# One decoder layer on one core: queries and keys stored in DRAM by batch, packed adapters, new instruction orders

**Trace summary.** One profiled execution on the slowest core, in us unless ns is written; L12 is line 12 of the kernel. 1 busy time (PEld: TensorE's weight loads), 2 busy tenths in 40 slices (PEclk: granted clock), 3 DMA queues, 4 the chain that ended last, 5 costly groups with the idle time before them and its releaser, 6 DMA issues.

```text
span 737.2 us, 17715 instructions
## 1 busy us (share of the span) xinstructions
PE 663.7 (90%) x6421; PEld 415.0 (56%) x6421; DVE 547.6 (74%) x1033; ACT 487.7 (66%) x1236; POOL 440.9 (60%) x488
## 2 busy tenths in 40 slices
PE   0699999999999998999899899999899898888987
PEld 0355555556666655666565566666566655544543
DVE  4897878688489668839766873995687787779764
ACT  2764675468767765875776677677376898865632
POOL 1244348346857675675667557667555679968930
PEclk9999999999999999999999999999999999999999
DMA  7658675442690355138035513503523320200113
GB/s 210 220 169 216 171 203 162 111 113 51 106 184 14 81 126 94 32 92 151 27 82 131 88 36 84 137 12 86 132 80 77 89 90 30 87 1 23 38 30 118
DMA packets 82987, 73.43 MB, mean 100 GB/s; under 512 B 46101, under 2 KB 71957, under 8 KB 82902
## 3 DMA queue, kind: packets, MB, share of 16 engines
q1 hardware_dynamic: 82140, 71.86, 39.9%
...
## 4 chain that ended last, share of the span: by engine, by line
PE 58%; DVE 15%; POOL 6%; SPq 6%; issue 5%; DMA 5%; ACT 4%; POOLq 0%; ACTq 0%; DVEq 0%
PE b_ps L67 43%; DVE b_mx L1145 4%; PE b_ps L1469 3%; DMA b_cst<-in_ctx 3%; PE b_ps L1485 2%; SPq L568 2%; PE b_ps L1497 2%; DVE b_wrow L1153 2%; SPq L560 2%; DMA b_late<-in_w_wq 2%; POOL b_late L724 2%; PE b_ps L1545 1%; POOL k_ch L780 1%; PE b_ps L1499 1%; PE b_ps L1522 1%
## 5 line engine op out<-in xcount | busy, mean ns | idle before, releaser
L724 POOL TENSOR_TENSOR b_late<-b_late 128x300 f16<-128x300 f32 x256 | 197.7, 796 | 118.1 <-ACT b_late L898 117.5
L67 PE MATMUL b_ps<-k_xWkv,k_ch 128*128 128x512 f16 (+1 forms) x576 | 132.2, 379 | 0.0
...
L1145 DVE TENSOR_REDUCE b_mx<-b_ps 100x1 f32<-100x722 f32 x128 | 115.2, 900 | 18.4 <-PE b_ps L1469 17.4
L895 ACT ACTIVATE b_late<-b_ps 128x300 f32<-128x300 f32 x256 | 110.4, 431 | 18.4 <-PE b_ps L1485 15.7
L898 ACT ACTIVATE b_late<-b_ps 128x300 f16<-128x300 f32 x256 | 112.6, 440 | 3.0 <-PE b_ps L1497 2.1
L719 POOL TENSOR_TENSOR k_ch<-b_cst,k_ch 128x361 f16<-128x361 f32 x64 | 61.3, 962 | 78.9 <-ACT k_ch L861 78.9
L67 PEld LDWEIGHTS b_ps<-k_ch,k_xWkv 128*128 128x128 f16 x768 | 73.4, 98 | 42.4 <-DVE b_keys L1132 1.9
...
L1469 PE MATMUL b_ps<-b_late 96*128 96x361 f16 x256 | 61.6, 322 | 17.4 <-DVE b_mx L1145 17.2
...
L1485 PE MATMUL b_ps<-b_late 128*128 128x100 f16 x768 | 55.3, 209 | 3.3 <-ACT b_late L886 1.2
L869 ACT ACTIVATE b_keys<-b_ps,cols 128x361 f16<-128x361 f32 x64 | 36.1, 566 | 31.7 <-PE b_ps L67 31.5
...
L1485 PEld LDWEIGHTS b_ps<-b_late 128*128 128x128 f16 x768 | 43.8, 99 | 13.7 <-DVE b_keys L1132 1.2
...
...
...
## 6 DMA issues: line engine op xcount, KB each, us to landing
b_late<-b_keys SPq DMA_DIRECT2D x192, 90.2 KB, 2.2
...
b_self<-q SPq DMA_DIRECT2D x24, 100.0 KB, 4.5
b_self<-k SPq DMA_DIRECT2D x24, 100.0 KB, 4.6
b_late<-b_q SPq DMA_DIRECT2D x96, 25.0 KB, 1.9
...
```

The source lines that it names most:

```text
L67: mm = pe.matmul(out, stationary(a, c), moving(b, c), start=(start and i == 0), stop=(stop and i == len(steps) - 1))
L724: pool.tensor_tensor(pl[:, arg % 2, half, 0:T], p32[:, (2 * H * n + 2 * arg + t) % 3], ph[:, arg % 2, half, 0:T], ALU.subtract).then_inc(s ...
L895: act.activation(p32[:, (2 * H * n + 2 * arg + t) % 3], src, ACT.Exp, scale=SC).then_inc(s_p32, 1)
L1145: dve.tensor_reduce(mx[:, arg:arg + 1], ps[0:T, MX:MX + 2, 0:SH], AX.XY, ALU.max).then_inc(mx_done, 1)
```

**Starting point.**

| what | value |
|---|---|
| median of 3 runs | 742.02 us (738.89 to 742.75) |
| profiled execution, its own time | 739.0 us |
| its span in the profile | 737.2 us |
| mean granted TensorE clock | 0.991 |
| TensorE matmul busy | 663.7 us (90%) |
| VectorE busy | 547.6 us (74%) |
| ScalarE busy | 487.7 us (66%) |
| GpSimd busy | 440.9 us (60%) |
| DMA packets, under 512 bytes | 82,987, 46,101 |

**Task.**

```python
def _L0_attn_ref(x, wq, bq, wk, bk, wv, bv, wg, bg, wo, bo, wd, bd, gamma, beta):
    Q, K, V = (proj(wq, bq), proj(wk, bk), proj(wv, bv))       # 16 heads of 32
    Q, K = (rope(Q), rope(K))                                  # x1, x2 = t[..., ::2], t[..., 1::2]
    scores = jnp.einsum('bhqd,bhkd->bhqk', Q, K) / scale
    scores = scores + pos_diff[None, None] * log_decay[:, :, None, None]
    attn = jax.nn.softmax(scores, axis=-1)
    out = jnp.einsum('bhqk,bhkd->bqhd', attn, V)
    ...                                                        # normalised per batch and head (on), gate = silu(x @ wg.T + bg)
    return gate * on @ wo.T + bo

def _L0_xattn_ref(query, key, value, Wq, bq, Wk, bk, Wv, bv, Wo, bo):
    ...                                                        # 100 queries on 722 context tokens, 16 heads
    return out @ Wo.T + bo

def _L0_ffn_ref(x, W_base, b_base, W_enc, b_enc, W_dec, b_dec, W_down, b_down, W_up, b_up, connected_idx):
    base = jnp.einsum('btd,de->bte', x, W_base) + b_base
    h = jax.nn.relu(jnp.einsum('btd,ndh->nbth', x, W_enc) + b_enc[:, None, None, :])
    recon = jnp.einsum('nbth,nhd->nbtd', h, W_dec) + b_dec[:, None, None, :]
    losses = jnp.mean((recon - x[None]) ** 2, axis=(2, 3))
    adp = connected_idx[jnp.argmin(losses, axis=0)]
    mid = jax.nn.relu(jnp.einsum('btd,bdr->btr', x, W_down[adp]) + b_down[adp][:, None, :])
    return base + jnp.einsum('btr,brd->btd', mid, W_up[adp]) + b_up[adp][:, None, :]

x = x + _L0_attn_ref(_layernorm(x), ...)
x = x + _L0_xattn_ref(_layernorm(x), ctx_1024, ctx_1024, ...)
x = x + _L0_ffn_ref(_layernorm(x), ...)
```

**Patch.** The queries and keys lie in DRAM by batch, then plane, then feature, with the features so ordered that the heads of one feature stand side by side; a load reads 8 heads x 100 tokens in a row (1600 bytes) where it read 200 bytes, and a store writes 200 bytes in a row where it wrote 800. Four stores take the place of two. The tiles q1 and k1 lose the 28 columns of padding behind each head. The loads of the self attention and the key and query stacks become tasks of their own (ss0 to ss2, kst0 to kst5, qs0 to qs3) that SyncE's list places one by one. The adapter's biases are packed behind its two matrices, so that an adapter is two transfers and not five; the first four wait for the last output product of the cross attention. The lists of all five engines are new.

```diff
 ORDER = {
     "SP": """
-        c0 c1 sscore3 smean c2 c3 c4 kst0 c5 nproj sgate c6 c7 kst1 tproj sout3
+        c0 c1 smean c2 c3 ss0 ss1 kst0 kst1 c4 ss2 kst2 qs0 c5 qs1 qs2 sgate c6 qs3 c7 sout3 kst3 kst4 tproj kst5
     """.split(),
...
-NAD, ADAPTER_DMAS = 4, 5
+NAD, ADAPTER_DMAS = 4, 2
...
-        q1 = view(own, 0, (P, H, P), F16)
-        k1 = view(own, 4096, (P, H, P), F16)
+
+        q1 = view(own, 0, (P, H * T + P - T), F16)
+        k1 = view(own, 4096, (P, H * T + P - T), F16)
...
-            def key_stack(pair):
-
-                for g in range(3):
-                    for r in range(HPC):
-                        sp.dma_start(kst[HD * g:HD * (g + 1), 2 * HPC * pair + r:2 * HPC * (pair + 1):HPC, 0:S],
-                                     keys[HD * r:HD * (r + 1), 2 * pair:2 * pair + 2, KPLANES[g], :]).then_inc(s_kst[pair], 16)
-
-            def self_stacks(n):
+            def key_stack(pair, g):
+                for r in range(HPC):
+                    sp.dma_start(kst[HD * g:HD * (g + 1), 2 * HPC * pair + r:2 * HPC * (pair + 1):HPC, 0:S],
+                                 keys[HD * r:HD * (r + 1), 2 * pair:2 * pair + 2, KPLANES[g], :]).then_inc(s_kst[pair], 16)
+
+            def self_stack(n, g):
                 for i in range(2):
-                    sp.wait_ge(a_qout[i], 16 * len(QK) // (2 if n < HALF else 1))
-                for g in range(3):
-                    for stack, src, planes, s in ((q1, d["q1"], QPLANES, s_self[0]), (k1, d["k1"], KPLANES, s_self[1])):
-                        sp.dma_start(stack[HD * g:HD * (g + 1), :, 0:T],
-                                     src[planes[g], :, bass.ds(n * T, T)].rearrange("(h w) t -> w h t", w=HD)).then_inc(s, 16)
+                    sp.wait_ge(a_qout[i], 32 * len(QK) // (2 if n < HALF else 1))
+                for stack, src, planes, s in ((q1, d["q1"], QPLANES, s_self[0]), (k1, d["k1"], KPLANES, s_self[1])):
+                    sp.dma_start(stack[HD * g:HD * (g + 1), 0:H * T].rearrange("w (j x) -> w j x", j=2),
+                                 src[n, planes[g]].rearrange("(j w h) t -> w j (h t)", j=2, w=HD)).then_inc(s, 16)
...
                     for pl_ in range(2):
-                        sp.dma_start((d["q1"], d["k1"])[w][pl_, 2 * P * j:2 * P * (j + 1), hf * NT:(hf + 1) * NT]
-                                     .rearrange("(p a) t -> p a t", a=2), qhl[:, arg % 2, pl_]).then_inc(a_qout[arg % 2], 16)
+                        for a in range(2):
+                            to = (d["q1"], d["k1"])[w][HALF * hf:HALF * (hf + 1), pl_, P * (2 * j + a):P * (2 * j + a + 1)]
+                            sp.dma_start(to.rearrange("n p t -> p n t"), qhl[:, arg % 2, pl_, a].rearrange("p (n t) -> p n t", t=T)
+                                         ).then_inc(a_qout[arg % 2], 16)
...
-                elif task == "nproj":
+                elif task == "qs":
...
-                    for r in range(HPC):
-                        for g in range(3):
-                            sp.dma_start(qst[HD * g:HD * (g + 1), n % 2, r:H:HPC, 0:T],
-                                         q2[HD * r:HD * (r + 1), QPLANES[g], :, :]).then_inc(s_qst[r], 16)
+                    for g in range(3):
+                        sp.dma_start(qst[HD * g:HD * (g + 1), n % 2, arg:H:HPC, 0:T],
+                                     q2[HD * arg:HD * (arg + 1), QPLANES[g], :, :]).then_inc(s_qst[arg], 16)
...
                     if n < NAD:
-                        sp.wait_ge(st_ready, ST_AT["S", H - 1, B - 1] + 2)
+
+                        sp.wait_ge(pv_done, H * B)
...
-                    for dst, src in ((wd32[k], d["w"]["down"]), (wu32[k][0:R], d["w"]["up"]), (bdn[:, k], d["b_down"])):
+                    for dst, src in ((wd32[k], d["w"]["down"]), (wu32[k], d["w"]["up"])):
                         sp.dma_start(dst, src[a]).then_inc(s_ad[k], 16)
-                    sp.dma_start(wu32[k][R:R + 1], d["b_up"][bass.ds(a, 1), :]).then_inc(s_ad[k], 16)
-                    sp.dma_start(wu32[k][R + 1:R2], d["rows"][7:8, :]).then_inc(s_ad[k], 16)
...
-                elif (task, arg) == ("sscore", NG - 1):
-                    sp.wait_ge(pj_ready, ready_of(task, arg, n))
-                    self_stacks(n + 1)
+                elif task == "ss":
+                    sp.wait_ge(pj_ready, ready_of("sscore", NG - 1, n))
+                    self_stack(n + 1, arg)
...
-                        mm = pe.matmul(ps[:, bank, j * T:(j + 1) * T], q1[0:96, h, :], k1[0:96, h, 0:T],
+                        mm = pe.matmul(ps[:, bank, j * T:(j + 1) * T], q1[0:96, T * h:T * h + P], k1[0:96, T * h:T * (h + 1)],
                                        start=True, stop=True)
...
-    return dict(q1=mk("q1", (2, E, TOK), F16), k1=mk("k1", (2, E, TOK), F16), v1=mk("v1", (TOK, H * VW), F16),
+    return dict(q1=mk("q1", (B, 2, E, T), F16), k1=mk("k1", (B, 2, E, T), F16), v1=mk("v1", (TOK, H * VW), F16),
```

More of the change, by code:

```diff
@@ L80 @@
     "PE": """
-        M0 sscore0 smean sscore1 sscore2 M1 k0 sscore3 M2 v0 M3 k1 M4 W0 k2 svar S0 k3 M5 strans0 k4 O0 S1 M6 k5 M7 k6 M8
-        S2 strans1 M9 W1 sturn O1 sout0 strans2 M10 S3 sproj S4 O2 M11 O3 S5 k7 M12 sout1 W2 O4 strans3 M13 S6 O5 nturn S7
-        v1 M14 O6 S8 S9 O7 M15 nproj O8 S10 v2 W3 S11 O9 v3 sout2 S12 sout3 O10 O11 S13 v4 S14 ttrans O12 v5 S15 O13 tproj
+        M0 smean sscore0 sscore1 sscore2 M1 k0 M2 v0 M3 sscore3 k1 M4 W0 k2 svar S0 k3 M5 strans0 k4 O0 S1 M6 k5 M7 k6 M8
+        S2 strans1 O1 W1 M9 sturn strans2 sout0 M10 S3 sproj S4 O2 S5 O3 M11 k7 M12 sout1 W2 strans3 O4 O5 S6 M13 nturn S7
+        v1 M14 O6 S8 S9 M15 O7 nproj O8 S10 v2 O9 S11 W3 v3 sout2 S12 O10 sout3 O11 S13 v4 S14 O12 ttrans v5 S15 O13 tproj
         O14 O15
@@ L119 @@
-        O14.0 O15.0
+        gn0.0 gn1.0 gn2.0 gn3.0 gn4.0 Q0.0 gn5.0 gn6.0 Q1.0 Q2.0 gn7.0 V0.0 Q3.0 dp0.0 V1.0 G0.0 Q4.0 k0.0 G1.0 k1.0 Q5.0
+        dp1.0 G2.0 sscore0.0 sscore1.0 Q6.0 sscore2.0 G3.0 sscore3.0 Q7.0 strans0.0 strans1.0 V2.0 V3.0 sout0.0 strans2.0
+        strans3.0 sscore0.1 sout1.0 G4.0 sscore1.1 sout2.0 V4.0 sout3.0 k2.0 G5.0 sscore2.1 smean.0 sscore3.1 V5.0
+        strans0.1 k3.0 svar.0 k4.0 G6.0 v0.0 sout0.1 strans1.1 V6.0 sturn.0 v1.0 strans2.1 sproj.0 k5.0 v2.0 sout1.1
@@ new lines @@
+        nturn.0 k6.0 sout2.1 strans3.1 sscore0.2 nproj.0 sscore1.2 k7.0 sout3.1 v3.0 v4.0 M0.0 v5.0 M1.0 smean.1 k0.1 M2.0
+        k1.1 M3.0 v0.1 M4.0 svar.1 W0.0 k2.1 M5.0 S0.0 k3.1 sscore2.2 S1.0 M6.0 v1.1 M7.0 O0.0 S2.0 k4.1 M8.0 sturn.1 O1.0
+        W1.0 strans0.2 M9.0 S3.0 sproj.1 S4.0 O2.0 M10.0 O3.0 S5.0 S6.0 sscore3.2 M11.0 O4.0 k5.1 nturn.1 O5.0 strans1.2
+        M12.0 W2.0 S7.0 O6.0 nproj.1 M13.0 sout0.2 S8.0 v2.1 O7.0 M14.0 S9.0 sout1.2 O8.0 M15.0 S10.0 strans2.2 W3.0 O9.0
+        S11.0 O10.0 S12.0 k6.1 O11.0 S13.0 v3.1 O12.0 S14.0 k7.1 strans3.2 S15.0 O13.0 v4.1 O14.0 sout2.2 sout3.2 O15.0
@@ L120 @@
+        v5.1
     """.split(),
     "ACT": """
[L122 to L125, removed]
@@ L131 @@
-        S14.0 k7.1 c7.2 S15.0 v4.1 v5.1
+        gs0.0 c0.0 gn0.0 c1.0 gn1.0 gt0.0 gs1.0 gt1.0 gw0.0 gn2.0 gs2.0 c2.0 gn3.0 gt2.0 gw1.0 gt3.0 gn4.0 gw2.0 gn5.0
+        gt4.0 c3.0 gs3.0 gn6.0 c4.0 gt5.0 gw3.0 gn7.0 gw4.0 gt6.0 gw5.0 c5.0 gw6.0 H0.0 gt7.0 gw7.0 Vs0.0 c6.0 H1.0 gw8.0
+        Vs1.0 c7.0 H2.0 dec2.0 gw9.0 Gs0.0 c0.1 H3.0 gw10.0 dec3.0 k0.0 dec4.0 gw11.0 k1.0 c1.1 Gs1.0 H4.0 Gs2.0 H5.0 c2.1
+        c3.1 sexp0.0 sexp1.0 sexp2.0 Gs3.0 sexp3.0 strans0.0 strans1.0 gw12.0 Vs2.0 strans2.0 strans3.0 Vs3.0 Gs4.0 gw13.0
@@ new lines @@
+        H6.0 Vs4.0 k2.0 sexp0.1 Gs5.0 sdev.0 c4.1 c5.1 strans0.1 k3.0 svar.0 gw14.0 Vs5.0 sexp1.1 Gs6.0 c6.1 k4.0
+        strans1.1 gw15.0 sexp2.1 sturn.0 v0.0 Vs6.0 v1.0 strans2.1 gw16.0 k5.0 sln.0 sexp3.1 H7.0 v2.0 nturn.0 gw17.0 k6.0
+        strans3.1 nproj.0 c7.1 k7.0 v3.0 c0.2 v4.0 sexp0.2 v5.0 sdev.1 k0.1 v0.1 k1.1 c1.2 W0.0 svar.1 k2.1 S0.0 S1.0 k3.1
+        sexp1.2 v1.1 sexp2.2 S2.0 k4.1 sturn.1 W1.0 c2.2 S3.0 strans0.2 S4.0 sln.1 S5.0 S6.0 k5.1 nturn.1 strans1.2 c3.2
+        S7.0 W2.0 sexp3.2 nproj.1 S8.0 v2.1 S9.0 c4.2 S10.0 strans2.2 W3.0 S11.0 S12.0 k6.1 S13.0 c5.2 v3.1 c6.2 S14.0
@@ L132 @@
+        k7.1 S15.0 strans3.2 c7.2 v4.1 v5.1
     """.split(),
     "DVE": """
[L134 to L137, removed]
@@ L143 @@
[L143 to L145 removed]
+        gs0.0 gv0.0 gs1.0 gt0.0 gv1.0 gs2.0 gw0.0 gv2.0 gt1.0 dec0.0 gt2.0 gw1.0 gt3.0 gs3.0 gt4.0 gv3.0 gw2.0 R0.0 gw3.0
+        gt5.0 gw4.0 gt6.0 gw5.0 R1.0 gt7.0 gw6.0 Vs0.0 gw7.0 R2.0 gw8.0 dp0.0 R3.0 gw9.0 Vs1.0 R4.0 dec2.0 pad0.0 dec3.0
@@ new lines @@
+        dec4.0 k0.0 k1.0 Gs0.0 gw10.0 dp1.0 R5.0 Gs1.0 Gs2.0 sscore0.0 sscore1.0 smax0.0 smax1.0 sscore2.0 smax2.0 R6.0
+        sscore3.0 Gs3.0 smax3.0 R7.0 strans0.0 strans1.0 Vs2.0 sscore0.1 strans2.0 sout0.0 smax0.1 Vs3.0 strans3.0 sout1.0
+        sscore1.1 sout2.0 gw11.0 sout3.0 Gs4.0 ssum.0 k2.0 Vs4.0 smean.0 gw12.0 sdev.0 sscore2.1 gw13.0 svar.0 Gs5.0
```

(93 more changed lines are left out.)

92 lines of the change are left out of this document (19 added, 73 removed).

**Estimate beforehand.** The prediction took TensorE to bound the kernel, with about 4.2 us idle per 64 us period between about 160 and 645 us. Its sum was 742 - 9 (periods) - 1 (end) + 1 (stores) = 733 us, range 718 to 746.

**After the run.** Change in run time: -0.34%.

| what | before | after |
|---|---|---|
| median (20 runs each, same chips) | 740.86 us (736.95 to 743.54) | 737.80 us (734.46 to 742.72) |
| ratio after to before | | 0.9966, 95% interval 0.995 to 0.9982 |
| profiled execution's span | 737.2 us | 735.7 us |
| DMA packets | 82,987 | 73,331 |

The change made the kernel faster by about 2.5 us by the ratio (0.34%), 3.1 us by the medians; 733 had been forecast. Behind this small number stand large ones. The line of the products for the maxima (task M, the first products of the cross attention) gives marks to cut the run by: it stands in both kernels, 256 times, and its first and last starts bound the batches' cross attention. First the kernel before, then the changed one; the columns are minimum, median and longest duration in ns, then the first and last start in us.

What follows compares the result with a forecast made beforehand.

Steps and rivals of the forecast that it cites:

- I book 1 us lost: At the start, up to about 110 us: stores in 200-byte runs cost only 1 us, as TensorE is full there.
- at most 44 us of sixteen DMA engines: At the start: 12,288 more stored packets, 16,384 for 4,096, cost all sixteen DMA engines at most 44 us.
- the other side: Before 158 us: short stores queue ahead of weights and first self attention loads, TensorE starves some 15 us; 748 us; slower 0.17.
- The credit of 19 us for the first two batches' loads: At the start: 19 us of DMA engine time saved on these loads, set against the stores' 44 us.
- one price of 57 ns: Average time of queue 1's packets before the change, used to price the extra stored packets.
- The gain in the periods (9 us): Between about 160 and 645 us: context chunk wait mostly leaves the chain; 1.5 of 4.2 us idle per period, six periods.
- The end (1 us): At the kernel's end: two adapter loads instead of five shorten it by perhaps 1 us.

**Why the prediction was right in its direction and wrong in its size.**

Measured were 737.8 us where 733 were forecast: 2.5 us gained instead of some 9. The sum forecast 9 us less in the periods, 1 us less at the end and 1 us more at the start; in the profiles these came to 10.5 us less, 9.3 us less and 18.3 us more. Only the first was near. That the time still lies in the range owes something to luck: a gain at the end that was not foreseen paid for half of a loss that was not booked. The parts of the change come to this (ratios to the kernel before on the same chip; start, middle and end from one profile each, cut at the first and last start of the products for the maxima, which are the cross attention's first products):

| kernel | median us | ratio to before | start | middle | end |
|---|---|---|---|---|---|
| before | 740.86 | 1 | 144.0 | 468.9 | 124.3 |
| new lists alone | 720.91 | 0.9737 | 142.8 | 455.1 | 121.8 |
| new lists and packed adapters | 714.59 | 0.9673 | 142.8 | 455.0 | 114.0 |
| the whole change | 737.80 | 0.9966 | 162.3 | 458.4 | 115.0 |
| the whole change, stores in runs of 800 bytes | 716.83 | 0.9698 | 141.8 | 456.6 | 114.4 |
| new layout alone, old lists | 745.68 | 1.008 | 155.6 | 465.2 | 124.3 |

**The main cause.** The change is two good parts and a bad one. New lists and packed adapters together take 3.3% off, about 24 us. The stores of queries and keys in runs of 200 bytes put about 21 us back, nearly all of it in the start: with those stores in runs of 800 bytes and the same lists and transfers, the kernel took 716.83 us instead of 737.8, and its first product for the maxima started at 141.8 us instead of 162.3. (That kernel's loads read permuted tokens, so it times the stores and computes something else.) The loss belongs to the short stores in these lists, not to the stores alone: in the old lists the whole layout, long reads and short stores, cost 0.8%, 6 us, and in the new ones 3%, some 22 us.

**The step that failed: "I book 1 us lost" for the stores.** The prediction had the amount nearly right. It counted 12,288 more stored packets and at most 44 us of sixteen DMA engines; the runs with short and long stores differ by 0.416 x 735.7 - 0.364 x 712.8 = 46.6 us of them. What it got wrong is that this would hide. For that it gave no more reason than a TensorE without idle time from 57 to 110 us, beside a DMA share of 0.76. But the buffers of the next queries come free only when a store has landed, and the first self attention's loads wait for stores too: in the changed kernel two stores of 9.9 and 10.9 us stand one after the other in the chain of waits, and the self attention's first product starts at 84.4 us instead of 73.3. From 30 to 110 us TensorE was busy throughout before (first row) and is busy for only 68.8 us now (second row; after the stretch and its length stands TensorE's busy time, at the end its granted clock, the DMA share and GB/s):

```profile
30.00:110.00 80.00, 80.00 (x526) 44.38 (x525) 69.28 (x126) 49.16 (x98) 33.35 (x27) 1.00 0.70 193
30.00:110.00 80.00, 68.78 (x401) 36.24 (x400) 57.81 (x93) 37.26 (x69) 23.86 (x20) 0.91 0.78 141
```

After it had idled, its granted clock fell as well, to a mean of 0.91 there (part of that time at 1.2 instead of 2.4 GHz); with long stores it stayed at 1.00, the upper level. The rest of the 18.3 us arises behind this; 4.1 us of it are a wait for the first cross attention's queries, whose transfer stands behind the last of the short stores in SyncE's new list. The prediction named this way to the other side (15 us of starving, 748 us) and gave slower a chance of 0.17; the loss came, and larger, but the lists and the packing paid for it.

**The credit of 19 us for the first two batches' loads was probably too high.** It was set against the stores' 44 us, and one price of 57 ns was used for all packets of the queue. In the new lists the stores' extra packets took 46.6 x 16 / 12,288 = 61 ns each. The loads' extra packets, with 200 bytes instead of 1600, took (0.386 x 711.8 - 0.364 x 712.8) x 16 / 21,248 = 12 ns, as a mean over all eight batches. At that price the 5,376 packets of two batches are 4 us of sixteen engines, not 19; what those two batches took by themselves no run shows.

**The gain in the periods (9 us) had the right place and nearly the right size.** The middle shrinks by 10.5 us in the changed kernel and by 13.8 us with the new lists alone, and ScalarE's wait for context chunks, named as the cause, falls from 12.6 to 1.7 us in the stretch from 165 to 600 us. The new order is enough for this without the longer reads, which the prediction had put beside it: with the old layout the middle is 455.0 us, with long reads and long stores 456.6; in the old lists the long reads may be worth 3.7 us. That the chunks are the whole cause is not shown. TensorE itself doesn't wait for them but mostly for VectorE's maxima, in that stretch 16.0 us before and 10.0 after:

```profile
PE b_ps L1469 <- DVE b_mx L1145: 16.0, 23, 1.7
```

```profile
PE b_ps L1473 <- DVE b_mx L1149: 10.0, 15, 2.9
```

VectorE's list is new as well, and whether SyncE's list alone does it, or the other four too, was not tried.

**The end (1 us) was mis-sized.** It shrank by 9.3 us. With the old layout and five adapter loads instead of two the end takes 121.8 us instead of 114.0, and the whole 720.91 instead of 714.59, whose intervals overlap. With the short stores in, the same edit left the total at 737.33 us, though its end was 4.8 us longer in the profile; why the total didn't show it is not settled beyond that start and middle came out 5.1 and 2.6 us shorter in that profile with nothing changed there. So the profiles show what the packing does to the end, and the totals hardly.
